# Weight casts, gathers and the shift moved earlier, unread products, and plain transposes in a cross-attention block

## The edit

All weights are loaded at the start and cast before the first scores, ScalarE making the high parts and VectorE and GpSimd the low ones. In the first pair ScalarE's queue carries k's gathers and the shift; in later pairs SyncE issues k's gathers ahead of the waits for q. The patterns of KR and KM are copied at other places, and the context is transposed without the column that held its sum, which VectorE adds. `keep_warm` adds products that nothing reads. In the last pair the second MLP product runs between the groups of the first and goes out by tiles.

```diff
+        LAST = (A[1], A[2], ST[0], ST[1])
...
+        def gather_k_for_maxima(eng, j):
+            eng.wait_ge(k_stored, K_STORES * (j + 1))
+            for_max = KR[M:RROWS].bitcast(F32).rearrange("p h b m -> p h (b m)")
+            per_head = kd[0].rearrange("(h d) n -> d h n", d=D)
+            for a in range(3):
+                eng.dma_start(for_max[a * D:(a + 1) * D, a:H - 1:3], per_head[:, a:H - 1:3]).then_inc(qr_loaded, 16)
+            eng.dma_start(for_max[2 * D:, H - 1:H], per_head[:, H - 1:H]).then_inc(qr_loaded, 16)
+
+        def gather_k_for_scores(eng, j):
+            eng.wait_ge(s_mm, PB * j)
+            for a, part in enumerate((0, 0, 1)):
+                eng.dma_start(KM[M + a:SHIFT:3].bitcast(F32).rearrange("p h b m -> p h (b m)"),
+                              kd[part].rearrange("(h d) n -> d h n", d=D)).then_inc(qm_loaded, 16)
+
+        def spread_shift(eng, j):
+            eng.wait_ge(shiftT_done, j + 1)
+            eng.dma_start(sd, shiftT.bitcast(F32)).then_inc(shift_stored, 16)
+            eng.wait_ge(shift_stored, 16 * (j + 1))
+            eng.dma_start(QM[SHIFT:ALIVE].bitcast(F32).rearrange("o h (t p) -> o (h t) p", p=P),
+                          sd[0:H * TT].unsqueeze(0)).then_inc(shift_loaded, 16)
+            eng.dma_start(QM[ALIVE:SROWS].bitcast(F32).rearrange("o h (t p) -> o h t p", p=P),
+                          sd[H * TT:].unsqueeze(0).unsqueeze(0).to_broadcast([1, H, TT, P])).then_inc(shift_loaded, 16)
...
             for dst, src in ((raw_kv, kv_w), (raw_q, q_w)):
                 sp.dma_start(dst[:], src.rearrange("(k p) n -> p k n", p=P)).then_inc(qkv_loaded, 16)
             load_mask(0)
-            sp.wait_ge(vecs_loaded, 7 * 16)
-            sp.wait_ge(qkv_loaded, 2 * 16)
+            for dst, src in ((raw_w1, fc1_w), (raw_w2, fc2_w)):
+                sp.dma_start(dst[:], src.rearrange("(k p) n -> p k n", p=P)).then_inc(mlp_loaded, 16)
             for qq in range(2):
                 for i in range(4):
                     rows = slice(32 * i + 16 * qq, 32 * i + 16 * qq + 16)
                     sp.dma_start(raw_p[rows], proj_w.rearrange("(q g i d) c -> q i d g c", q=2, g=G, i=4)[qq, i]).then_inc(pw_loaded, 16)
-            for dst, src in ((raw_w1, fc1_w), (raw_w2, fc2_w)):
-                sp.dma_start(dst[:], src.rearrange("(k p) n -> p k n", p=P)).then_inc(mlp_loaded, 16)
             load_ctx(1)
-            sp.wait_ge(pat_done, 2)
             store_k(0)
-            load_xa(1)
             store_q(0, 0)
             store_q(0, 1)
-            gather_for_maxima(0)
-            gather_for_scores(0)
+            gather_q_for_maxima(0)
+            gather_q_for_scores(0)
+            load_xa(1)
             load_mask(1)
             load_xin(0, 0)
-            spread_shift(0)
 
             def body(j, par, mlp, prep, ahead):
                 if ahead:
                 if prep:
                     store_k(j + 1)
                     store_q(j + 1, 0)
+                    gather_k_for_maxima(sp, j + 1)
                     store_q(j + 1, 1)
-                    gather_for_maxima(j + 1)
-                    gather_for_scores(j + 1)
+                    gather_q_for_maxima(j + 1)
+                    gather_k_for_scores(sp, j + 1)
+                    gather_q_for_scores(j + 1)
                 if mlp:
                     store(j - 1, 1 - par, 0)
                 if ahead:
                 if mlp:
                     store(j - 1, 1 - par, 1)
                 if prep:
-                    spread_shift(j + 1)
+                    spread_shift(sp, j + 1)
                     load_xin(j + 1, 1 - par)
...
             pairs_of(sp, body)
-            store(PAIRS - 1, 1, 0)
-            store(PAIRS - 1, 1, 1)
-            sp.wait_ge(y_stored, 32 * PAIRS)
+            for t in range(TT):
+                sp.wait_ge(y_done, 2 * (PAIRS - 1) + t + 1)
+                sp.dma_start(out.rearrange("b (t p) c -> p (b t) c", p=P)[:, (PAIRS - 1) * TT + t:(PAIRS - 1) * TT + t + 1, :],
+                             xin[1][:, t:t + 1]).then_inc(y_stored, 16)
+            sp.wait_ge(y_stored, 32 * (PAIRS - 1) + 16 * TT)
...
+            def fc2_weight_low(n):
+                pool.wait_ge(w_hi_done, 2 * KC + 1 + n + 1)
+                hi, lo, raw, _ = mlp_weight_part(n)
+                pool.tensor_tensor(lo, raw, hi.bitcast(F32), ALU.subtract).then_inc(setup2_done, 1)
+
             rstd_x(0)
+            for n in range(4, 8):
+                fc2_weight_low(n)
             rstd_x(1)
...
+            act.activation(KM[:].rearrange("p h b m -> p (h b) m"), pat_m[0:SROWS].to_broadcast([SROWS, H * NB, MX]),
+                           ACT.Copy).then_inc(pat_done, 1)
             mask_for_maxima(0)
-            act.wait_ge(setup_done, QKV_READY)
+            act.wait_ge(setup_done, 2 + 1)
             k_high(0)
             q_high(0, 0)
             q_high(0, 1)
+            act.wait_ge(pat_done, 2)
+            gather_k_for_maxima(act, 0)
+            gather_k_for_scores(act, 0)
+            proj_weight_high()
+            for n in range(8):
+                mlp_weight_high(n)
             mask_for_scores(0)
-            proj_weight_high()
             shift_rows(0)
+            spread_shift(act, 0)
 
             def body(j, par, mlp, prep, ahead):
                 for p in range(PB):
                         q_high(j + 1, 0)
                     if prep and p == 7:
                         q_high(j + 1, 1)
-                if not mlp:
-                    for n in range(8):
-                        mlp_weight_high(n)
...
+                per_batch = cT_cols.rearrange("p k (b m) -> p (k b) m", m=MX)
+                dve.tensor_reduce(per_batch[:, :, M:MX], per_batch[:, :, 0:M], X, ALU.add).then_inc(c_sum_done, 1)
+                dve.wait_ge(c_sum_done, j + 1)
                 dve.tensor_copy(cT_hi[:], cT_cols).then_inc(cT_hi_done, 1)
                 dve.wait_ge(cT_hi_done, j + 1)
...
             normalise_x(0)
-            dve.wait_ge(vecs_done, 2)
+            for k in range(KC):
+                weight_low(kvw_lo[:, k], raw_kv[:, k], kvw_hi[:, k], 2, k, k + 1)
+            dve.wait_ge(bias_mm, 1)
+            dve.tensor_copy(bias[:, 0:2 * G], ST[1][:, 0:2 * G]).then_inc(setup_done, 1)
+            cT_split(0)
+            xT_split(0, 0)
+            for k in range(KC):
+                weight_low(qw_lo[:, k], raw_q[:, k], qw_hi[:, k], 0, k, KC + k + 1)
+            xT_split(0, 1)
             for k in range(KC):
                 dve.tensor_scalar(bv_in[:, k], count[:, 0], vecs[:, 3, k:k + 1], None, ALU.mult).then_inc(bv_in_done, 1)
-            for k in range(KC):
-                weight_low(kvw_lo[:, k], raw_kv[:, k], kvw_hi[:, k], 2, k, k + 1)
-            dve.wait_ge(bias_mm, 2)
-            dve.tensor_copy(bias[:, 0:2 * G], F[1][:, 0:2 * G]).then_inc(setup_done, 1)
-            dve.tensor_copy(bv[:], ST[0][0:MX, 0:C]).then_inc(setup_done, 1)
-            cT_split(0)
-            for k in range(KC):
-                weight_low(qw_lo[:, k], raw_q[:, k], qw_hi[:, k], 0, k, KC + k + 1)
-            xT_split(0, 0)
-            xT_split(0, 1)
-            dve.wait_ge(setup_done, QKV_READY)
             k_low(0)
-            dve.tensor_copy(KM[:].rearrange("p h b m -> p (h b) m"), pat_m[0:SROWS].to_broadcast([SROWS, H * NB, MX])).then_inc(pat_done, 1)
+            dve.tensor_copy(KR[:].rearrange("p h b m -> p (h b) m"), pat_r[0:RROWS].to_broadcast([RROWS, H * NB, MX])).then_inc(pat_done, 1)
             q_low(0, 0)
             q_low(0, 1)
+            dve.wait_ge(bias_mm, 2)
+            dve.tensor_copy(bv[:], ST[0][0:MX, 0:C]).then_inc(setup_done, 1)
+            dve.wait_ge(setup_done, QKV_READY)
             v_values(0)
             proj_weight_low()
-            ln_stats(1)
-            ln_moments(1)
+            for n in range(4):
+                mlp_weight_low(n)
+            fc1_bias_evacuate()
             for r in range(RBANKS):
                 row_max(0, r)
             shifts(0)
+            ln_stats(1)
+            ln_moments(1)
             normalise_ctx(1)
             normalise_x(1)
 
                     xT_split(j + 1, 1)
                     k_low(j + 1)
                     q_low(j + 1, 0)
-                if not mlp:
-                    for n in range(8):
-                        mlp_weight_low(n)
...
-                        last = pe.matmul(cT_cols[:, k, b * MX:(b + 1) * MX], cn[:, b, k * P:(k + 1) * P], isum[:],
-                                         start=True, stop=True)
+                        last = pe.transpose(cT_cols[:, k, b * MX:b * MX + M], cn[:, b, k * P:(k + 1) * P], ident[0:M, 0:M])
...
+            def fc2_last(k):
+
+                pe.wait_ge(g_lo_done, HC * (PAIRS - 1) + k + 1)
+                for t in range(TT):
+                    tok = slice(t * P, (t + 1) * P)
+                    dst = LAST[t][:, 0:C]
+                    pe.matmul(dst, g_hi[:, k, tok], w2_hi[:, k], start=(k == 0), stop=False)
```

(124 more changed lines are left out.)

## The program it belongs to

```python
# x (32, 256, 256), context (32, 77, 256), mask (32, 256, 77); C = 256, H = 16 heads of D = 16
xq, ctx = layer_norm(x, qn_w, qn_b), layer_norm(context, cn_w, cn_b)
q = (xq @ q_w).reshape(B, N, H, D)
kv = (ctx @ kv_w).reshape(B, M, 2, H, D)
attn = einsum('bnhd,bmhd->bhnm', q, kv[:, :, 0]) * D ** -0.5
attn = softmax(where(mask, -max, attn))
x = x + einsum('bhnm,bmhd->bnhd', attn, kv[:, :, 1]).reshape(B, N, C) @ proj_w + proj_b
h = layer_norm(x, n2_w, n2_b)
x = x + gelu(h @ fc1_w + fc1_b) @ fc2_w + fc2_b     # hidden width 1024
```

## The kernel as it stood

| what | value |
|---|---|
| time of the profiled execution | 866.66 us |
| its span, first to last instruction | 864.8 us |
| PE busy | 788.1 us, 91% |
| DVE, ACT, POOL busy | 576.0, 556.9, 352.4 us |
| mean granted TensorE clock | 0.966 |
| granted clock 40 to 60, 60 to 75, 75 to 90, 90 to 140 us | 0.50, 0.58, 0.88, 0.83 |
| granted clock from 140 us on | 1.00 |
| DMA share 40 to 60 us | 1.07 |
| PE busy 190 to 700 us | 500.03 of 510 us |
| PE busy 800 to 865 us | 57.58 of 65 us |

### One profiled run, no edit

The page is one execution under the profiler, slowest core; times in us unless marked ns, Lnnn a source line. Parts: engine busy times, 40 slices in busy tenths (PEclk is TensorE's granted clock), DMA queues, the critical chain, the costliest instruction groups (busy, mean ns, idle before and its releaser), DMA issues.

```text
span 864.8 us, 17043 instructions
## 1 busy us (share of the span) xinstructions
PE 788.1 (91%) x5637; PEld 637.1 (74%) x5637; DVE 576.0 (67%) x1238; ACT 556.9 (64%) x765; POOL 352.4 (41%) x312
## 2 busy tenths in 40 slices
PE   4428589999999999999999999999999999999998
PEld 3326477869687777869787787869787787869587
DVE  4432966858687776858687776858586776858241
ACT  2405666766767766776767767776767767676732
POOL 2000243443626243453627243452627243442634
PEclk9858689999999999999999999999999999999999
DMA  6492646749393856749394856749393856739100
GB/s 199 119 128 85 101 73 151 106 136 142 109 138 97 150 97 149 105 139 137 112 132 96 153 95 154 102 145 130 121 127 99 150 91 157 100 101 141 30 25 25
DMA packets 89447, 100.47 MB, mean 116 GB/s; under 512 B 9029, under 2 KB 63545, under 8 KB 89401
## 3 DMA queue, kind: packets, MB, share of 16 engines
q1 hardware_dynamic: 89088, 99.81, 61.1%
q10 hardware_dynamic: 328, 0.27, 0.2%
HBM read 69.22 MB, written 30.83 MB: 116 GB/s over the span
## 4 chain that ended last, share of the span: by engine, by line
PE 65%; POOL 8%; issue 5%; DMA 5%; ACT 4%; DVE 2%; SPq 0%; POOLq 0%; ACTq 0%; DVEq 0%
PE A L834 12%; POOL g_lo L433 8%; PE F L947 8%; PE ST L905 8%; PE F L834 7%; PE A L914 7%; PE F L948 7%; PE F L949 7%; DMA QM<-sd 3%; PE ST L887 2%; PE A L930 2%; ACT g_hi L535 2%; PE A L849 1%; PE A L842 1%; PE A L887 1%
## 5 line engine op out<-in xcount | busy, mean ns | idle before, releaser
L433 POOL TENSOR_TENSOR g_lo<-g_f,g_hi 128x512 fp32r<-128x512 f32 x128 | 178.3, 1397 | 178.9 <-ACT g_hi L535 163.3
L501 ACT ACTIVATE probs<-ST 78x512 f32<-78x512 f32 x256 | 137.6, 588 | 48.7 <-PE ST L905 45.7
L947 PE MATMUL F<-w_hi,g_hi 128*128 128x256 f32 x512 | 152.6, 298 | 0.7 <-POOL g_lo L433 0.7
L948 PE MATMUL F<-w_lo,g_hi 128*128 128x256 f32 x512 | 144.6, 282 | 0.0
L949 PE MATMUL F<-w_hi,g_lo 128*128 128x256 f32 x512 | 144.3, 282 | 0.0
L427 POOL TENSOR_TENSOR oT_lo<-g_f,oT_hi 128x512 fp32r<-128x512 f32 x32 | 41.2, 1287 | 234.5 <-ACT oT_hi L508 234.5
L533 ACT ACTIVATE g_f<-F,bias 128x512 f32<-128x512 f32 x128 | 88.1, 688 | 68.9 <-PE F L834 43.6
L834 PE MATMUL F<-xT_hi,w_hi 128*128 128x512 f32 x256 | 108.0, 422 | 11.5 <-ACT g_hi L535 9.8
L521 ACT ACTIVATE QM<-mask_u 77x2048 fp32r<-77x2048 uint8 x64 | 116.9, 1898 | 0.0
L947 PEld LDWEIGHTS F<-w_hi,g_hi 128*128 128x128 f32 x512 | 97.4, 190 | 19.5 <-issue 18.5
L905 PE MATMUL ST<-QM,KM 127*78 127x256 f32 x512 | 91.7, 293 | 20.7 <-DMA QM<-sd 15.8
(11 more groups left out here) (141 smaller groups left out, 1619.2 us busy)
## 6 DMA issues: line engine op xcount, KB each, us to landing
QM<-qd SPq DMA_DIRECT2D x48, 512.0 KB, 14.7
xa<-in_x SPq DMA_DIRECT2D x16, 512.0 KB, 4.0
qd<-q_hi SPq DMA_DIRECT2D x32, 256.0 KB, 2.1
qd<-q_lo SPq DMA_DIRECT2D x32, 256.0 KB, 2.1
xin<-in_x SPq DMA_DIRECT2D x16, 512.0 KB, 5.2
out<-xin SPq DMA_DIRECT2D x32, 256.0 KB, 5.9
QR<-qd SPq DMA_DIRECT2D x16, 480.0 KB, 5.3
KM<-kd SPq DMA_DIRECT2D x48, 156.0 KB, 6.8
```

Source lines behind the costliest of these rows:

```text
L433: pool.tensor_tensor(g_lo[:, k], g_f[k % 2][:], g_hi[:, k].bitcast(F32), ALU.subtract).then_inc(g_lo_done, 1)
L501: act.activation(probs[:, quad % NSLOT, 2 * (p % 2):2 * (p % 2) + 2], ST[p % 2][0:MX].rearrange("p (h n) -> p h n", n=N), ACT.Exp, scale=S ...
L947: pe.matmul(dst, g_hi[:, k, tok], w2_hi[:, k], start=(k == 0), stop=False)
L948: pe.matmul(dst, g_hi[:, k, tok], w2_lo[:, k], start=False, stop=False)
```

## A guess before measuring

TensorE was taken as busy without a gap mid-run, so gains lay mainly in its waits at the start, first pair and tail. Terms of minus 10, 11, 2, 3 and 3 took 866.7 to about 838 us; range 826 to 862 us.

## On the chip

The kernel now needs 3.0% less time.

The changed kernel takes 843.46 us (median of 4 runs, 842.42 to 844.8). Against the kernel before on the same chip the ratio is 0.9699, with a 95% interval of 0.9668 to 0.9731: faster by 3.0%, some 26 us. (The ratio leaves out two disturbed runs of the kernel before, of 902.93 and 1092.31 us; the other two took 869.41 and 870.0 us, so the median of 902.93 us given at the top is no measure to set 843.46 us against.)

The account below looks back on a forecast made before the run.

Parts of the forecast that it names:

- First pair, forecast minus 13: First pair of batches: without the MLP casts q's gather lands some 13 us earlier, minus 11; unread products lift clock, minus 2.
- The clock's term: First pair: the unread products may lift a TensorE clock of 0.83, minus 2 us.
- Start, forecast minus 10: Start: maxima 5 us earlier, the shift's 13 us cut to about 8, scores begin near 57 us.
- Middle, forecast minus 3: Middle: context product, 0.85 us a pair, becomes transposes of about half; VectorE gains a sum; minus 3 us over all pairs.
- Tail, forecast minus 3: Tail: second product runs inside the first, closing the wait at 850.9 us for the low part and neighbours, 3 us.
- The way to no gain: Transfers share 16 saturated engines, so earlier issues land no earlier; 8 us remain saved, 858 us; within 2% given 0.11.

## Looking back

### Why the forecast of a gain held, and where its terms were off

The kernel became faster by 3.0% (ratio 0.9699, 0.9668 to 0.9731) because two stretches in which TensorE waited became shorter: the first pair of batches by 12.4 us and the start by 9.9 us, of 24.4 us of span in all. The main cause is that the casts of the MLP weights no longer stand in the middle of the first pair. With the casts alone put back there, that pair took 51.8 instead of 42.4 us, 9.4 of the 12.4 us. The second cause is that q is ready earlier at the start: its gather went out at 29.48 instead of 39.53 us.

- **First pair, forecast minus 13.** It gave 12.4. The forecast had the casts in front of q's low part and its gather, with 2 us kept by the attention path (minus 11) and 2 us more from the clock. With the casts back, TensorE waited 10.8 us for the low part of the attention output, and for no gather: VectorE sat idle for 7.24 us until the casts could begin, and they held it from 74.48 to 79.55 us, with everything behind them. So the block was right, with 9.4 us for the 11; the path it held longest was the attention output, before the change too (4.5 us of TensorE's waiting, against 2.0 us for q's gather). The clock's term was right in size: without the unread products the clock averaged 0.64 instead of 1.00 from 85 to 95 us, with TensorE busy 7.38 of those 10 us, and the pair took 44.7 us, 2.3 more. The last 0.7 us were not traced.
- **Start, forecast minus 10.** It gave 9.9, but by other parts, so that the sum agrees is luck: one part came out 3 us larger and the other 3 us smaller. The forecast had 5 us from an earlier gather and 5 from a queue of its own for the shift. The maxima began 8.2 us earlier, and the shift's way from its issue to the first scores shrank only from 13.3 to 11.6 us. With the engines' old order of work put back alone, the first scores came at 62.6 instead of 57.7 us; with the transfers back on one queue in the old order, at 60.4; runs with the same start differ by 1.2 us. The step that failed here is that the shift is late because it stands behind other transfers in one queue. Its store takes 7.2 us although it stands alone in its queue: 34 KB of it share 16 engines that stay full (share 1.09) until about 52 us, and it lands at 53.26 us; before the change the engines were full until 62 us and it landed at 63.4. In the second pair of the changed kernel, with the engines at a share of 0.24, the same store took 1.7 us. The Trainium skill, in "DMA: Bandwidth & Descriptors", section "Issuing engines are not separate DMA queues", says that starting transfers from several engines saves only the issuing time. The trace agrees in so far as the store landed only when the engines had run dry, on its own queue (7.2 us) and behind the others (9.4 us). The Trainium skill, in the same page's section "Queues, rings and completion order", says that a transfer engine takes packets of its queues in turn. Taken by itself that would let the small store pass the large loads soon; this trace does not show it, with the landing at 53.26 us.
- **Middle, forecast minus 3.** This step failed: the middle came out at 681.0 instead of 680.6 us, no gain. The forecast took TensorE as busy without a gap there, so that what the transposes save would count in full. They do take less of TensorE (4.30 instead of 10.13 us in ten pairs), but that time lies ahead of scores that wait for ScalarE's first exponentials, and that wait rose from 2.2 to 5.6 us in ten pairs; with the old product put back it was 2.2 us again, and a pair took 48.74 instead of 48.69 us, 0.7 us in fourteen pairs. Against it stands a cost that the forecast put at nothing: the second counter of finished casts, for which ScalarE and TensorE wait in every pair though it is complete after the start. With that wait kept for the first pair alone the kernel took 840.59 us (ratio 0.9683) and the middle 677.7 us, 3.3 less. That is 2.9 us less than before the change, close to the forecast, but what gives these 2.9 us is not shown: the transposes were undone only with the counter in place.
- **Tail, forecast minus 3.** It gave 2.5 (1.7 to 2.5 in the other runs): the second MLP product of the last pair runs between the groups of the first, and TensorE's wait of 0.7 us for the last low parts is gone. No run undid this part alone, and the rest of the gain was not traced.
- **The way to no gain**, that saturated transfers land no earlier however early they are issued, holds for the shift alone (1.7 us gained of 5). The gathers themselves moved with q, and the full stretch of the transfer engines with them: it ended near 62 us before and near 52 us after.

It stays open why a pair is 0.27 us longer when one wait more stands in the programs of ScalarE and TensorE, and whether the start would be shorter with xa and xin, 512 KB each, behind the shift. Neither was tried.

### What to carry to other kernels

One-time work belongs where the engines wait for transfers anyway; put among the work of the first iteration, it delays what stands behind it in the program of its engine by its own length and by the idle time until its inputs come (here 5 us of work and 7.24 us idle). Where the transfer engines were full, a second queue helped little (7.2 us for the shift's store instead of 9.4): start the bytes earlier or move fewer of them ahead of the one that is waited for. Work that is taken off the busiest engine is worth only what the next wait leaves of it (here 0.7 us of 8 in fourteen pairs), and a wait that is complete after the first iteration should not stay in the loop (here 0.27 us a pair).

### What the runs showed of the hardware that was not expected

A semaphore wait that is long satisfied was not free: with one per pair on ScalarE and one on TensorE a pair took 48.68 to 48.74 us in five kernels, and without them 48.42 and 48.44 us in two. TensorE's wait for the gelus' high parts went with it (9.3 to 9.4 against 6.6 to 6.7 us in ten pairs). On ScalarE, gaps of about 1.2 us stood behind the shift's copy in about half of the pairs, only in kernels with these waits, and had no releaser in the profile; their number (five to seven in ten pairs) did not change the length of a pair. Whether the waits themselves cost the time, or how the changed programs lie, is not shown.
